# One transformer block on one core: constants on another queue, values spread by transfers, masks on ScalarE

**Trace summary.** One profiled execution on the slowest core, in us unless ns is written; L12 is line 12 of the kernel. 1 busy time (PEld: TensorE's weight loads), 2 busy tenths in 40 slices (PEclk: granted clock), 3 DMA queues, 4 the chain that ended last, 5 costly groups with the idle time before them and its releaser, 6 DMA issues.

```text
span 252.2 us, 5282 instructions
## 1 busy us (share of the span) xinstructions
PE 245.6 (97%) x2056; PEld 221.5 (88%) x2056; DVE 163.6 (65%) x386; ACT 150.0 (59%) x298; POOL 85.4 (34%) x92
## 2 busy tenths in 40 slices
PE   8979998999999999999999999999999999999995
PEld 7768886999999999888888999889998999899995
DVE  0559799998886558998738779959234422922521
ACT  2447986896688986678693555444547454745400
POOL 3288625774141507686402000005004990000000
DMA  7993722132000131261500000003200450000011
GB/s 243 378 321 132 270 62 69 44 127 86 0 3 3 47 82 44 85 206 40 166 7 0 4 0 1 3 0 96 73 0 26 144 166 0 3 0 0 3 43 42
DMA packets 13464, 19.02 MB, mean 75 GB/s; under 512 B 1136, under 2 KB 8960, under 8 KB 13440
## 3 DMA queue, kind: packets, MB, share of 16 engines
q1 hardware_dynamic: 13440, 18.69, 22.7%
HBM read 17.64 MB, written 1.05 MB: 74 GB/s over the span
## 4 chain that ended last, share of the span: by engine, by line
PE 88%; DVE 3%; DMA 2%; SPq 2%; POOL 2%; ACT 1%; issue 1%; POOLq 0%; DVEq 0%; ACTq 0%
PE psum L366 84%; DMA raw<-w 2%; POOL w1l L719 2%; ACT w1h L625 1%; PE psum L406 1%; PE psum L454 1%; PE psum L428 1%; PE psum L432 1%; PE psum L472 1%; SPq L314 1%; SPq L336 0%; DVE nk L787 0%; DVE w1l L898 0%; SPq L343 0%; DVE x2t_l L859 0%
## 5 line engine op out<-in xcount | busy, mean ns | idle before, releaser
L637 ACT ACTIVATE hid_h<-psum,keep_sb 128x512 fp32r<-128x512 f32 (+1 forms) x80 | 48.5, 606 | 64.2 <-PE psum L366 59.2
L903 DVE TENSOR_TENSOR hid_l<-hid,hid_h 128x512 fp32r<-128x512 f32 (+1 forms) x80 | 49.9, 636 | 51.1 <-ACT hid L638 50.9
L366 PE MATMUL psum<-w2h,hid_h 128*128 128x256 f32 x256 | 73.3, 286 | 0.0
L366 PE MATMUL psum<-w2h,hid_l 128*128 128x256 f32 x256 | 72.4, 283 | 0.0
L366 PE MATMUL psum<-w2l,hid_h 128*128 128x256 f32 x256 | 72.4, 283 | 0.0
L366 PE MATMUL psum<-x2t_h,w1h 128*128 128x512 f32 (+1 forms) x160 | 57.3, 358 | 1.2 <-DVE x2t_l L859 1.2
L366 PE MATMUL psum<-x2t_l,w1h 128*128 128x512 f32 (+1 forms) x160 | 56.0, 350 | 0.0
L366 PE MATMUL psum<-x2t_h,w1l 128*128 128x512 f32 (+1 forms) x160 | 55.5, 347 | 0.0
L366 PEld LDWEIGHTS psum<-w2h,hid_h 128*128 128x128 f32 x256 | 48.9, 191 | 2.4
L366 PEld LDWEIGHTS psum<-w2l,hid_h 128*128 128x128 f32 x256 | 48.9, 191 | 1.7
L366 PEld LDWEIGHTS psum<-w2h,hid_l 128*128 128x128 f32 x256 | 48.9, 191 | 0.0
(11 more groups left out here) (95 smaller groups left out, 306.3 us busy)
## 6 DMA issues: line engine op xcount, KB each, us to landing
raw<-w SPq DMA_DIRECT2D x48, 256.0 KB, 2.9
xt<-x_t SPq DMA_DIRECT2D x6, 384.0 KB, 4.4
head_sb<-head_t SPq DMA_DIRECT2D x3, 384.0 KB, 3.6
out<-acc SPq DMA_DIRECT2D x8, 128.0 KB, 2.1
b_sb<-b_rows SPq DMA_DIRECT2D x1, 512.0 KB, 4.6
head_sb<-x_t SPq DMA_DIRECT2D x1, 384.0 KB, 7.4
hid<-first SPq DMA_DIRECT2D x1, 256.0 KB, 4.7
keep_sb<-keep SPq DMA_DIRECT2D x1, 170.5 KB, 5.0
```

The lines of the kernel that those rows point to most:

```text
L366: return pe.matmul(o, a, b, start=first, stop=last, skip_group_check=not group)
L637: act.activation(hid_h[:, fc, 0:width], ps, ACT.Relu, bias=b1)
L903: dve.tensor_tensor(hid_l[:, fc, 0:width], hid[:, k % HR, 0:width], hid_h[:, fc, 0:width].bitcast(F32), ALU.subtract).then_inc(hidl_ready, 1)
```

**Starting point.**

| what | before |
|---|---|
| median of 3 runs (lowest to highest) | 254.66 us (254.45 to 254.77) |
| the profiled execution's own time | 254.25 us |
| its span | 252.2 us |
| TensorE matmul busy | 245.6 us (97%), 2056 instructions |
| VectorE busy | 163.6 us (65%) |
| ScalarE busy | 150.0 us (59%) |
| GpSimd busy | 85.4 us (34%) |
| DMA | 13,464 packets, 19.02 MB |
| granted TensorE clock, mean | 1.00 |

**Task.**

```python
# 64 images of 3x64x64, 16 patches (tokens) each: 1024 tokens, D = 256
h = patches @ W.T + b + pos_emb                # 768 -> 256
h = h + attention(layernorm(h))                # causal, 16 heads of 16, 16 tokens
h = h + experts(layernorm(h))                  # 4 experts, 256 -> 1024 -> 256
# attention: low-rank q, k, v by products of small weights, RMS norms of q and k,
#   softmax(scores + causal) @ v, output product
# experts:   u = sigmoid(x @ Wu + bu); k = ceil(4 u); y = relu(x W1 + b1) W2 + b2 (every expert)
#   out = sum over i of (k >= i) * u / i * y[expert (s + i - 1) % 4]
```

**Change tried.** The constants and the value weights are loaded by ScalarE's queue. The setup products come first on TensorE, and the warm-up has 6 matmuls instead of 8. The values are spread by SyncE in four transfers per group, each from 32 partitions of `vt` into the same partitions of `vs`, and the copies of ScalarE and GpSimd go. ScalarE writes the causal mask into the scores' PSUM bank after it has taken the queries, and the mask product goes (`MASK_FROM` is 0). The two query transposes in `keys` are issued as matmuls with `start` on the first alone. All five orders change; the beginnings are shown.

```diff
-WARM = 8
+MASK_FROM = 0
+WARM = 6
 SP_ORDER
-w.0-5 x.4 w.6-7 x.5 w.8 x.6 w.9 x.7 w.10-11 b2 w.12-47
+w.0-5 x.4-5 v.0 x.6 w.6-7 v.1 w.8 x.7 w.9-11 b2 w.12-16 v.2-3 w.17-21 v.4-5 w.22-28 v.6-7 w.29-47
 PE_ORDER
-patch.0.0-5 setup patch.1.0-1 setupv patch.1.2-5 hnt.0 patch.2.0-1 proj.0 patch.2.2 hnt.1 patch.2.3-4 proj.1
-patch.2.5 patch.3.0 keys.0 patch.3.1-5 scores.0 patch.4.0 keys.1 patch.4.1-5 probs.0 patch.5.0 hnt.2 patch.5.1-3
-hnt.3 scores.1 context.0 patch.5.4-5 probs.1 patch.6.0-3 context.1 x2t.0 patch.6.4-5 patch.7.0-4 proj.2 x2t.1
-patch.7.5 up.0.0 proj.3 up.0.1-2 keys.2 up.0.3-4 hnt.4 scores.2 up.0.5-6 keys.3 up.0.7 down.0.0 up.1.0 down.0.1
+setup patch.0.0-1 setupv patch.0.2-5 patch.1.0-5 patch.2.0 hnt.0 patch.2.1-2 proj.0 hnt.1 patch.2.3-5 proj.1
+patch.3.0-4 keys.0 patch.3.5 patch.4.0-3 keys.1 patch.4.4 scores.0 hnt.2 patch.4.5 patch.5.0-1 scores.1 patch.5.2
+hnt.3 patch.5.3-5 probs.0 patch.6.0 probs.1 patch.6.1-2 context.0-1 patch.6.3-5 patch.7.0-2 proj.2 patch.7.3-5
+x2t.0-1 proj.3 up.0.0-5 keys.2 up.0.6 keys.3 up.0.7 down.0.0 hnt.4 scores.2 hnt.5 scores.3 up.1.0 down.0.1 up.1.1
...
 POOL_ORDER
-power.0 lo.0.0-2 power.1 values.0 lo.0.3 lo.1.0-1 power.2 lo.1.2 power.3-4 lo.1.3 power2.0-1 values.2-3 lo.3.0-3
+power.0-1 hi.0.1 lo.0.0 hi.0.3 lo.0.1 power.2 lo.0.2-3 lo.1.0 power.3 hi.1.3 lo.1.2 hi.2.1-2 lo.2.0 power.4-5 lo.2.2
...
 # SyncE
+            def spread_values(g):
+                sp.wait_ge(vt_ready, g + 1)
+                if g < 2:
+                    sp.wait_ge(zero_done, 1)
+                else:
+                    sp.wait_ge(ctx_done, g - 1)
+                for n in range(4):
+                    rows = slice(32 * n, 32 * (n + 1))
+                    sp.dma_start(vs[rows, g % 2, :, :, :, n, 0:HD].rearrange("p c j h d -> p (c j h) d"),
+                                 vt[rows, g % 2, :, :].rearrange("p c (x d) -> p (c x) d", d=HD)).then_inc(v_spread[g % 2], 16)
...
-            sp.dma_start(keep_sb[:, 0:late], keep[:, 0:late]).then_inc(ld_keep, 16)
-            sp.dma_start(value_columns(0, VALUE_W), value).then_inc(ld_value, 16)
 # TensorE, keys
-                    r = pe.transpose(main_bank(g)[:, c * P:(c + 1) * P], normed[:, g % 4, c * P:(c + 1) * P], ident)
+                    r = pe.matmul(main_bank(g)[:, c * P:(c + 1) * P], normed[:, g % 4, c * P:(c + 1) * P], ident,
+                                  start=c == 0, stop=True, is_transpose=True, skip_group_check=True)
 # TensorE, scores
-                mm(main_bank(g)[:, 0:D], ident_b[:, :], causal_b[:, :].unsqueeze(1).to_broadcast([P, 2 * GI, T]), True, False, False)
+                if g < MASK_FROM:
+                    mm(main_bank(g)[:, 0:D], ident_b[:, :], causal_b[:, :].unsqueeze(1).to_broadcast([P, 2 * GI, T]), True, False,
+                       False)
 # TensorE, context
-                pe.wait_ge(v_ready, g + 1)
+                pe.wait_ge(v_spread[g % 2], 64 * (g // 2 + 1))
 # ScalarE, queries
-                r.then_inc(qs_ready, 1)
+                if g < MASK_FROM:
+                    r.then_inc(qs_ready, 1)
+                else:
+                    r.then_inc(q_taken, 1)
+                    act.wait_ge(q_taken, g - MASK_FROM + 1)
+                    act.activation(main_bank(g)[:, 0:D].rearrange("p (a k) -> p a k", k=T),
+                                   kp("causal").unsqueeze(1).to_broadcast([P, 2 * GI, T]), ACT.Copy).then_inc(qs_ready, 1)
...
+            act.dma_start(keep_sb[:, 0:late], keep[:, 0:late]).then_inc(ld_keep, 16)
+            act.dma_start(value_columns(0, VALUE_W), value).then_inc(ld_value, 16)
             act.wait_ge(ld_keep, 16)
 # VectorE, values
-                    dve.wait_ge(v_ready, g - 1)
+                    dve.wait_ge(v_spread[g % 2], 64 * (g // 2))
```

More of the change, by code:

```diff
@@ new lines @@
+hnt.3 patch.5.3-5 probs.0 patch.6.0 probs.1 patch.6.1-2 context.0-1 patch.6.3-5 patch.7.0-2 proj.2 patch.7.3-5
+x2t.0-1 proj.3 up.0.0-5 keys.2 up.0.6 keys.3 up.0.7 down.0.0 hnt.4 scores.2 hnt.5 scores.3 up.1.0 down.0.1 up.1.1
+probs.2-3 down.0.2 up.1.2 down.0.3 context.2-3 up.1.3 down.0.4 up.1.4 down.0.5 up.1.5 x2t.2 down.0.6 up.1.6 down.0.7
+up.1.7 x2t.3 down.1.0 proj.4-5 up.2.0 down.1.1 up.2.1 down.1.2 up.2.2 down.1.3 up.2.3 down.1.4 up.2.4 keys.4
+down.1.5 keys.5 up.2.5 down.1.6 up.2.6 down.1.7 scores.4-5 hnt.6 up.2.7 down.2.0 up.3.0 down.2.1 up.3.1 probs.4
@@ new lines @@
+down.2.2 probs.5 hnt.7 up.3.2 down.2.3 up.3.3 down.2.4 context.4 up.3.4 down.2.5 up.3.5 down.2.6 context.5 up.3.6
+down.2.7 x2t.4 up.3.7 down.3.0 up.4.0 x2t.5 down.3.1 up.4.1 proj.6-7 down.3.2 up.4.2 down.3.3 up.4.3 keys.6 down.3.4
+keys.7 up.4.4 down.3.5 up.4.5 down.3.6 scores.6-7 up.4.6 down.3.7 up.4.7 probs.6 down.4.0 up.5.0 probs.7 down.4.1
+context.6-7 up.5.1 down.4.2 up.5.2 x2t.6 down.4.3 x2t.7 up.5.3 down.4.4 up.5.4 down.4.5 up.5.5 down.4.6 up.5.6
+down.4.7 up.5.7 down.5.0 up.6.0 down.5.1 up.6.1 down.5.2 up.6.2 down.5.3 up.6.3 down.5.4 up.6.4 down.5.5 up.6.5
@@ L75 @@
+down.5.6 up.6.6 down.5.7 up.6.7 down.6.0 up.7.0 down.6.1 up.7.1 down.6.2 up.7.2 down.6.3 up.7.3 down.6.4 up.7.4
+down.6.5 up.7.5 down.6.6 up.7.6 down.6.7 up.7.7 down.7.0 up.8.0 down.7.1 up.8.1 down.7.2 up.8.2 down.7.3 up.8.3
+down.7.4 up.8.4 down.7.5 up.8.5 down.7.6 up.8.6 down.7.7 up.8.7 down.8.0 up.9.0 down.8.1 up.9.1 down.8.2 up.9.2
+down.8.3 up.9.3 down.8.4 up.9.4 down.8.5 up.9.5 down.8.6 up.9.6 down.8.7 up.9.7 down.9.0-7
 """
 ACT_ORDER = """
-hi.0.0-2 hnt.0 squares.0 hnt.1 root.0 squares.1 hi.0.3 hi.1.0 root.1 queries.0 values.1 hi.1.1-2 exp.0 queries.1
@@ L78 @@
[L78 to L86, removed]
+hnt.0 hi.0.0 squares.0 hnt.1 hi.0.2 root.0 hi.1.0-1 squares.1 root.1 queries.0 keys.0 hi.1.2 queries.1 hi.2.0 hnt.2
@@ new lines @@
+exp.0-1 hnt.3 probs.0-1 hi.2.3 hi.3.2-3 squares.2 x2t.0-1 root.2 squares.3 hidden.0.0-1 root.3 hidden.0.2-3
+sigmoid.0 hidden.0.4-5 queries.2-3 hidden.0.6 hnt.4-5 hidden.0.7 exp.2-3 hidden.1.0 probs.2-3 hidden.1.1-5 x2t.2
+hidden.1.6-7 x2t.3 squares.4-5 sigmoid.1 hidden.2.0 root.4 hidden.2.1-2 root.5 hidden.2.3-4 queries.4 keys.4
+queries.5 hidden.2.5-6 hnt.6 hidden.2.7 exp.4-5 hidden.3.0-1 hnt.7 hidden.3.2 probs.4 hidden.3.3 probs.5
+hidden.3.4-6 hi.5.0 x2t.4 hidden.3.7 hi.5.1-2 hidden.4.0 x2t.5 hi.5.3 hidden.4.1 squares.6-7 root.6-7 hidden.4.2-3
@@ L87 @@
+queries.6-7 hidden.4.4 keys.7 hidden.4.5 exp.6 hidden.4.6 exp.7 hi.7.2-3 hidden.4.7 probs.6-7 hidden.5.0-2 x2t.6-7
+hidden.5.3 sigmoid.2 hidden.5.4-7 hidden.6.0-7 hi.8.3 hidden.7.0-7 hidden.8.0-1 hi.10.2 hidden.8.2-6 hi.11.1
+hidden.8.7 hidden.9.0-7
 """
 DVE_ORDER = """
-position resid.0 stats.0 norm.0 setupv setupw resid.1 stats.1 norm.1 values.0 sums.0 normqk.0 values.1 sums.1
-resid.2 keys.0 normqk.1 resid.3 softmax.0 stats.2-3 norm.2 resid.4 stats.4 norm.3 softmax.1 context.0 resid.5
-logits.0 x2.0 lo.2.0 context.1 logits.1 resid.6 x2t.0 x2.1 norm.4 route.0 conditions.0 lo.2.1 values.2 sums.2 x2t.1
@@ L92 @@
[L92 to L101, removed]
+setupv position setupw resid.0 stats.0 norm.0 resid.1 stats.1 norm.1 values.0 sums.0 resid.2 stats.2 normqk.0
@@ new lines @@
+values.1 sums.1 norm.2 normqk.1 resid.3 stats.3 lo.1.1 keys.1 softmax.0 norm.3 resid.4 softmax.1 lo.1.3 stats.4
+resid.5 stats.5 lo.2.1 context.0 resid.6 context.1 x2.0 values.2 x2.1 sums.2 resid.7 x2t.0-1 logits.0-1 values.3
+route.0 conditions.0 sums.3 norm.4-5 low.0.0-1 normqk.2 low.0.2-3 normqk.3 low.0.4-5 keys.2-3 lo.2.3 softmax.2-3
+low.0.6-7 weights.0 low.1.0 stats.6-7 low.1.1 context.2 low.1.2-3 x2.2 context.3 low.1.4-5 x2.3 mix.0 x2t.2 low.1.6
+logits.2 x2t.3 norm.6 values.4 logits.3 route.1 norm.7 values.5 sums.4-5 low.1.7 low.2.0 conditions.1 weights.1
@@ new lines @@
+low.2.1 normqk.4-5 low.2.2-4 keys.5 mix.1 low.2.5 softmax.4-5 low.2.6-7 low.3.0-3 context.4 logits.4 low.3.4 x2.4
+context.5 low.3.5-6 x2.5 low.3.7 x2t.4 mix.2 logits.5 low.4.0 x2t.5 values.6 low.4.1 sums.6 values.7 sums.7
+normqk.6-7 keys.6 lo.6.3 low.4.2-4 softmax.6-7 low.4.5 mix.3 lo.7.0 low.4.6 lo.7.1-3 low.4.7 context.6-7 x2.6
+logits.6 x2.7 low.5.0-1 x2t.6 low.5.2 x2t.7 logits.7 route.2 conditions.2 low.5.3 weights.2 low.5.4-6 mix.4
+bias.0.0-3 bias.1.0-1 low.5.7 bias.1.2 low.6.0-2 bias.1.3 low.6.3-6 mix.5 low.6.7 low.7.0-6 mix.6 low.7.7 low.8.0-6
@@ L102 @@
+mix.7 low.8.7 low.9.0-6 mix.8 low.9.7 mix.9
 """
 POOL_ORDER = """
-power.0 lo.0.0-2 power.1 values.0 lo.0.3 lo.1.0-1 power.2 lo.1.2 power.3-4 lo.1.3 power2.0-1 values.2-3 lo.3.0-3
-power.5-7 power2.2-3 values.5 lo.4.0-2 power2.4 lo.4.3 power2.5 hi.5.0-3 hi.6.0-2 values.6-7 hi.6.3 hi.7.0-3
-power2.6-7 hi.8.0-3 lo.9.0-3 hi.10.0 lo.10.0 hi.10.1 lo.10.1 hi.10.2 lo.10.2 hi.10.3 lo.10.3
+power.0-1 hi.0.1 lo.0.0 hi.0.3 lo.0.1 power.2 lo.0.2-3 lo.1.0 power.3 hi.1.3 lo.1.2 hi.2.1-2 lo.2.0 power.4-5 lo.2.2
@@ L107 @@
+hi.3.0 power2.0 hi.3.1 power2.1 lo.3.0-3 power.6-7 power2.2-3 hi.4.0 lo.4.0 hi.4.1 lo.4.1 hi.4.2-3 lo.4.2-3
+power2.4-5 lo.5.0-2 hi.6.0-3 lo.5.3 lo.6.0-2 hi.7.0-1 power2.6-7 hi.8.0-2 lo.8.0-3 hi.9.0-3 lo.9.0-1 hi.10.0-1
```

(33 more changed lines are left out.)

**Outcome.** Run time went up by 1.4%.

The changed kernel took 258.07 us (median of 4, 257.23 to 258.62) beside 254.56 us (median of 4, 253.79 to 254.77) before: a ratio of 1.0145, 95% interval 1.0125 to 1.0165. The change made the kernel 3.5 us slower; 3 us of gain were forecast. The profiled execution took 258.62 us over a span of 256.8 us.

The account below looks back on a forecast made before the run. The prediction took TensorE to bound the kernel: 2.4 us from waits plus 1.7 from masks minus 0.8 for the start gave 3.3 us, less a few tenths for new waits: 251.6 us, range 249.5 to 254.2.

Parts of the forecast that it names:

- the price of the start: Setup products on TensorE begin later than the patches did, after constants and a 0.63 us copy: 0.5 to 1 us lost.
- the new waits: Waits that the change itself brings to TensorE, expected to take back a few tenths of the 3.3 us gain.
- the two waits it named: TensorE's 1.5 us before the first groups' second transpose, 1.2 us before the first expert matmul: mostly gone, 2.4 us gained.
- The masks: Mask products leave TensorE, 0.21 us each, eight times: 1.7 us gained; ScalarE's writing of them charged at nothing.
- TensorE bounds the kernel: TensorE works through nearly the whole span, so only its waits and the work it no longer executes can be won.
- The way to slower that was named: Short runs queue behind weights or delay them; every context product waits about 0.8 us: 256 us (chance of slower 0.14).

**Why the prediction was wrong.**

The main cause of the slowdown is TensorE's rate at the start, on a schedule that passes the delay on to the end. The change put the setup products first on TensorE, and their constants were ready only at 5.3 us, 1.2 us after the shortened warm-up had ended. After that wait TensorE ran at half rate until 13.4 us (patch instructions 0.43 us apart instead of 0.22), where the kernel before was at full rate from about 5.2 us. With four more warm-up matmuls and nothing else changed, three of six executions took 255.05 us and three 259.1; the profile of a quick one has full rate from 5.4 us, the same waits afterwards, and every milestone 3.5 us earlier, from the first transpose (13.66 against 17.22 us) to the last matmul (250.38 against 253.89). These 3.5 us are as large as the measured slowdown, 258.07 against 254.56 us.

The slow start is only half of the miss, though. The forecast was 251.6 us, 6.5 us below the measured time, and with a quick start the kernel still took 255.05 us, above the whole predicted range. Two terms of the sum failed, each by about 3 us.

The first is the price of the start. The prediction said that the setup products begin later than the patches did, "which costs 0.5 to 1 us". The delay itself was sized right: 5.34 us against 4.75, 0.6 us. What was left out is the rate of the work behind it, another 3.5 us. The Trainium skill, "TensorE: Matmul & The Clock Gate", Part 1, says that "the default state is throttled, and activity releases the throttle"; the trace agrees, as the first warm-up instructions follow one another after 0.21 us and the same form takes 0.11 us later. The same section says that the number of slow matmuls at the start of one kernel differs from run to run; the two groups of executions 4.1 us apart would fit that, but no execution of the later group was profiled.

The second is the new waits, of which the forecast expected "a few tenths". That the two waits it named, 2.7 us, would go was right: neither is in the waits of the changed kernel. But 3.4 us of new ones appeared after the start, the longest 1.5 us ahead of an x2 transpose at 69.2 us, for a norm of VectorE, whose own list leads up to it from 58.0 us on. For a quick start the sum then comes to about nothing: 2.7 us of waits and 1.7 us of masks gained, 3.6 us of new waits and 0.8 us of a later start (5.58 against 4.75 us) lost. Measured were 0.6 us more than before; no single wait shows this rest.

The masks were priced rightly as TensorE's time, 0.21 us each in the traces, but not all of it reaches the end: with all eight put back, on top of 10 warm-up matmuls, the kernel took 1.8 us more in the quick group of executions and 1.1 us in the other. Of the 1.6 us between the profiled ones of the quick groups, 0.5 us is a later start, so about 1.0 us belongs to the masks, and TensorE waits 0.6 us less elsewhere.

That TensorE bounds the kernel was right, and what was drawn from it was not complete: TensorE is counted as busy at half rate too, so a share of 97% doesn't say that the work is done at full speed.

That the old kernel doesn't suffer from a slow start was not seen either. With its warm-up cut to four matmuls its patches ran at half rate and its first transpose came 1.2 us later, but it took 254.40 us against 254.42: the second group's transpose waited 1.5 us for weight splits and GpSimd anyway. Removing this wait, which the prediction booked as gain, also removed the slack that hid such a delay. On the new orders the start is on the path, and the whole delay reaches the end. Whether the old orders would have hidden all of a 3.5 us delay was not tried; from its length, the wait could have hidden 1.5 us (an estimate).

The way to slower that was named, short transfers that hold up weights and context products, didn't occur: the transfers land after a median of 2.1 us, at most 4.1, and no wait of TensorE names them or a weight. Under the old orders the three new mechanisms (values spread by transfers, masks by ScalarE, constants on ScalarE's queue) together took 254.16 us against 254.50 (0.9989, 0.9976 to 1.0002), so they did not make that kernel slower.

What stays open: what decides in one execution when the rate rises. Over the eight profiled executions it goes with the wait behind the warm-up. Where the profile shows no wait there, the rate rose between 3.9 and 6.5 us: in the kernel before, in the changed kernel with 10 warm-up matmuls, with masks on either engine, with the patches put first again, and with the new mechanisms under the old orders. Behind a wait of 0.4 to 1.2 us, in the changed kernel with 6 and with 8 warm-up matmuls and in the kernel before with 4, it rose between 9.6 and 13.4 us. Putting the patches first again gave four close executions (257.03 to 257.48 us). Against this stand the later groups with 10 warm-up matmuls, three of six executions and two of four, of which none was profiled: either the rate rose late there without a wait, or something else differed. That the wait is the reason is therefore likely and not shown.

**What to carry to other kernels.**

A wait between the warm-up and the first work can come at far more than its length (here 1.2 us of wait and 3.5 us of cost), because the work after it may run at half rate; read the distance from matmul to matmul at the start, not the busy share. Before taking away a wait early in a schedule, ask what else it was hiding: here the old wait hid a start that was 1.2 us late. Add up the new waits of a new order as carefully as the old ones that it removes: 2.7 us went and 3.4 us came. And time several executions before trusting one: a kernel whose start is on the path can fall into two groups of times though nothing in it differs.

**What the runs showed of the hardware.**

The column of granted clock stood at 1.00 while matmuls of the same form ran at 0.43 us and later at 0.22 us apart; only the distances showed the lower level. TensorE stayed at it for 8 us of unbroken work, from 5.34 to 13.4 us, after a wait of 1.2 us; in the kernel before, 4 us of unbroken warm-up were followed by full rate. Once the rate had risen, a wait of 1.6 us for a piece of the patches, with the new mechanisms under the old orders, did not bring the lower one back: behind it the patches were again 0.22 us apart.

Four transfers of 32 KB that are cut into short runs took SyncE's queue 3.6 us to issue for the first group (20.29 to 23.89 us); over all groups such a transfer landed a median of 2.1 us after issue.
